# Attention scores from stacked parts of q and k, one fp32r pass, with the stacks made through DRAM

## The chip, the cores and the metric

The kernel runs on 1 core of one Trainium2 chip. The metric is the device time in microseconds (us), the median of several executions; less is better. TensorE multiplies, VectorE (DVE) and ScalarE (ACT) work elementwise, GpSimd (POOL) helps, and SyncE (SP) issues the DMAs. "fp32" below is the ordinary four-byte matmul, which the program runs as two instructions (passes); "fp32r" is the rounded four-byte type, one instruction per matmul.

## The reference

Four residual steps on x (32 sequences, 128 tokens, 128 features): a LoRA adapter, an attention with 16 heads of 8 dimensions over padded keys, a mixture of one chosen and two shared experts, and a mixture of two chosen and three shared experts. The attention, cut to what matters:

```python
q = (query @ Wq + bq).reshape(b, l2, H, DH).transpose(0, 2, 1, 3)
k = (key @ Wk + bk).reshape(b, l1 + l2, H, DH).transpose(0, 2, 1, 3)
score_prev = jnp.einsum('bhqd,bhkd->bhqk', q, k[:, :, :l1]) * SCALE
score_self = (q * k[:, :, l1:]).sum(-1, keepdims=True) * SCALE
score_prev = jnp.where(mask[:, None, None, :], score_prev, -jnp.inf)
weights = jax.nn.softmax(jnp.concatenate([score_prev, score_self], -1), axis=-1)
```

## The kernel before

The 32 sequences go in 8 groups of 4 (index `b`). Everything is held transposed: features on the 128 partitions, tokens along the free dimension, so `q`, `keys` and so on are 128 x 4 x 128. A group passes two pipelines: attention (group `i`) and the two expert layers (group `j = i - 1`), interleaved.

The expert layers are 32 units (`UNITS`). Unit `u` is a first half `f1` (input times wi, into `bank_h`), a relu copy on ScalarE (`h_hi` or `h_ex`, L1141 and L1144), for shared experts a low part `h_lo` on VectorE (L1426), and a second half `f2`. Units 0 to 3 and 12 to 19 use fetched expert weights (`ring`, 6 slots of 512 KB) and fp32 matmuls (L902, L935). The other 20 are shared experts in three fp32r passes for each half (high by high, low by high, high by low; L655, L656, L660).

The order of the work is written out by hand: `START` (first group), `SECOND`, `STEADY` (once for each of t = 2 to 7) and `LAST`. Each map gives at a place like `24.5: [p("proj"), ...]` which attention steps stand behind which unit; `a` is the group t, `p` the group after it, `f` the expert group before it, `l` the one before that. Each engine walks the same lists and takes the steps for which it has a handler, in order, so a waiting instruction holds up all behind it on its engine. At place u+0 a step stands between f1(u) and f2(u-1), at u+0.5 behind f2(u-1).

The attention steps of a group: `lora1`, `lora2`, `split_x`, `split_s` (input in high and low fp32r parts), `proj` (three products of three passes, for keys, k_self and q; ScalarE copies them out; VectorE overwrites padded keys by the first key, which leaves the softmax maximum unchanged), `proj_v` twice, `self` (the self score), then `S(b)` and `M`: scores of all 16 heads of sequence b in 4 PSUM banks, and VectorE's maximum over keys, two reductions of 128 x 1024 for each b. Then `mexp`, `mt`, `m_heads` bring the negated maxima into a form that TensorE can add; `E(b)` (`E_keys` and `E_max`) computes the scores again, transposed, with the maximum subtracted; `X` takes exponentials on ScalarE, two of 128 x 1024 for each b; `AV` multiplies by v; `fin`, `rec`, `att`, `wo` finish.

For S the 128 rows of q are 4 row groups `g` of 32 partitions, each with 4 heads `jj`. VectorE makes `k_heads`, four copies of keys, each masked to one head of every row group, and `q_heads` likewise (128 x 512 each). One matmul per row group then gives four heads:

```python
for g in range(G):
    rows = slice(J * DH * g, J * DH * (g + 1))
    last = nc.tensor.matmul(scores(i, b)[:, g], q[rows, b], k_heads[rows, :, b, :], start=True, stop=True)
```

These are 32-row fp32 matmuls of 512 columns; E_keys is the same with keys as weights and `q_heads` moving. S(0) waits for `dve_k_heads`, S(b) for the maxima of b-1, E(b) for the exponentials of b-1.

SP's queue is one list too: ring fetches (`refill`, at unit u for the slot freed by unit u-2), `load` of x, `load_s`, the store of the output (`mix3`).

## Time and profile before

| | |
|---|---|
| median of 3 runs | 656.72 us (656.62 to 657.64) |
| profiled execution, own time | 656.96 us |
| its span, first to last instruction | 655.2 us |
| TensorE busy, mean granted clock | 97%, 0.989 |
| VectorE, ScalarE, GpSimd busy | 61%, 51%, 21% |
| DMA moved | 61.2 MB, mean 93 GB/s |

Busy time is a share of the span. TensorE's matmuls are pipelined and overlap in the records, so how much one really adds is read from the chain that ended last, in which each piece begins where the one before it ends.

### The profile page before, as it was taken

The numbers are of one execution on the slowest core, as the hardware profiler recorded it, in microseconds if no ns is written. First come the engines' busy times: TensorE is split into PE (matmuls) and PEld (weight loads), VectorE is DVE, ScalarE is ACT, GpSimd is POOL, SyncE is SP. The second block draws the span as 40 slices with busy tenths as digits, with TensorE's granted clock in tenths as the row PEclk, the third lists the DMA queues.
The fourth block names the chain that finished last, engine by engine and source line by source line (L and its number), as shares of the span: only waits on it lengthen the run. The fifth ranks groups of instructions, "written<-read, shape, count | busy, mean of one in ns | idle before, by whom it ended". The sixth has DMA issues, their size and how long they took to land.

```text
span 655.2 us, 12470 instructions
## 1 busy us (share of the span) xinstructions
PE 634.5 (97%) x4662; PEld 476.8 (73%) x4662; DVE 397.9 (61%) x829; ACT 336.4 (51%) x540; POOL 137.7 (21%) x199
## 2 busy tenths in 40 slices
PE   8969999999999999999999999999999999999996
PEld 6447676576787768777687767877687776979785
DVE  5887744874566638665566745676386655542426
ACT  3835375537545374544736375453745447354442
POOL 2211030036002430026002070024300260006000
PEclk9979899999999999999999999999999999999999
DMA  7044042013160313404061131603134040604100
GB/s 276 16 162 165 13 161 99 18 35 126 66 210 1 113 49 138 138 2 144 17 230 47 35 126 65 210 1 108 55 136 139 1 141 5 226 33 146 63 3 17
DMA packets 20147, 61.16 MB, mean 93 GB/s; under 512 B 3380, under 2 KB 3832, under 8 KB 20088
## 3 DMA queue, kind: packets, MB, share of 16 engines
q1 hardware_dynamic: 19224, 60.05, 27.0%
q8 instruction: 38, 0.62, 0.4%
q10 hardware_dynamic: 864, 0.32, 0.2%
q14 instruction: 21, 0.17, 0.1%
HBM read 58.26 MB, written 2.10 MB: 92 GB/s over the span
## 4 chain that ended last, share of the span: by engine, by line
PE 85%; DVE 8%; ACT 4%; issue 2%; POOL 0%; DVEq 0%; ACTq 0%; POOLq 0%
PE banks L902 14%; PE banks L935 13%; PE banks L655 13%; PE banks L660 12%; PE banks L656 11%; PE banks L743 4%; PE banks L852 4%; PE banks L828 3%; DVE m_nat L1361 2%; PE banks L957 2%; ACT m_heads L1090 2%; ACT h_hi L1144 1%; PE banks L727 1%; PE banks L690 1%; PE banks L696 1%
## 5 line engine op out<-in xcount | busy, mean ns | idle before, releaser
L1426 DVE SCALAR_TENSOR_TENSOR h_lo<-banks,h_hi 128x512 fp32r<-128x512 f32 x160 | 110.2, 689 | 130.6 <-ACT h_hi L1144 130.2
L1144 ACT ACTIVATE h_hi<-banks 128x512 fp32r<-128x512 f32 x160 | 95.7, 598 | 107.7 <-PE banks L660 103.7
L902 PEld LDWEIGHTS banks<-x,ring 128*128 128x128 f32 x768 | 94.7, 195 | 21.6 <-issue 11.6
L902 PE MATMUL banks<-x,ring 128*128 128x128 f32 x768 | 104.8, 282 | 1.6 <-DVE x L1515 0.8
L935 PE MATMUL banks<-h_ex,ring 128*128 128x128 f32 x768 | 103.6, 278 | 0.0
L935 PEld LDWEIGHTS banks<-h_ex,ring 128*128 128x128 f32 x768 | 94.5, 192 | 6.2 <-ACT h_ex L1141 2.1
L1361 DVE TENSOR_REDUCE m_nat<-banks 128x8 f32<-128x1024 f32 x64 | 76.5, 1217 | 26.5 <-PE banks L743 25.6
L1141 ACT ACTIVATE h_ex<-banks,wab_g 128x512 f32<-128x512 f32 x64 | 44.0, 688 | 68.0 <-PE banks L902 67.6
L1085 ACT ACTIVATE probs<-banks 128x1024 f32<-128x1024 f32 x64 | 64.4, 1026 | 26.6 <-PE banks L835 25.4
L655 PE MATMUL banks<-x_hi,sh_hi 128*128 128x512 f32 (+1 forms) x168 | 74.1, 441 | 0.0
L655 PE MATMUL banks<-h_hi,sh_hi 128*128 128x512 f32 x160 | 70.1, 438 | 0.4
L660 PE MATMUL banks<-h_lo,sh_hi 128*128 128x512 f32 x160 | 65.4, 408 | 2.0 <-DVE h_lo L1426 1.8
L660 PE MATMUL banks<-x_lo,sh_hi 128*128 128x512 f32 (+1 forms) x168 | 65.0, 387 | 0.0
L656 PE MATMUL banks<-x_hi,sh_lo 128*128 128x512 f32 (+1 forms) x168 | 64.8, 386 | 0.0
L656 PE MATMUL banks<-h_hi,sh_lo 128*128 128x512 f32 x160 | 62.7, 392 | 0.0
L655 PEld LDWEIGHTS banks<-h_hi,sh_hi 128*128 128x128 f32 x160 | 30.0, 187 | 27.4 <-ACT h_hi L1144 11.0
L1144 ACT ACTIVATE h_ex<-banks 128x512 f32<-128x512 f32 x32 | 19.1, 597 | 51.1 <-PE banks L902 51.1
L630 POOL TENSOR_TENSOR kf<-s,k_self 128x256 f32<-128x256 f32 x16 | 11.6, 726 | 158.4 <-DVE k_self L1409 158.4
L592 POOL TENSOR_TENSOR vpad<-v_sb,mask_g 128x128 f32<-128x128 f32 x32 | 15.9, 496 | 133.8 <-ACT v_sb L1070 133.8
L1158 ACT ACTIVATE outs<-banks 128x512 f32<-128x512 f32 x54 | 32.3, 597 | 22.6 <-PE banks L660 16.9
L655 PEld LDWEIGHTS banks<-x_hi,sh_hi 128*128 128x128 f32 x168 | 31.7, 189 | 16.3 <-issue 9.0
L660 PEld LDWEIGHTS banks<-h_lo,sh_hi 128*128 128x128 f32 x160 | 30.0, 188 | 17.2 <-DVE h_lo L1426 11.2
(187 smaller groups left out, 921.3 us busy)
## 6 DMA issues: line engine op xcount, KB each, us to landing
ring<-experts SPq DMA_DIRECT2D x96, 512.0 KB, 4.1
x<-xT SPq DMA_DIRECT2D x8, 256.0 KB, 2.8
s<-sT SPq DMA_DIRECT2D x8, 256.0 KB, 3.6
out<-x SPq DMA_DIRECT2D x7, 256.0 KB, 2.0
ring<-shared SPq DMA_DIRECT2D x3, 512.0 KB, 6.3
outs<-shared SPq DMA_DIRECT2D x2, 512.0 KB, 8.1
wraw<-wqkvo SPq DMA_DIRECT2D x1, 256.0 KB, 5.1
const<-consts ACTq DMA_DIRECT2D x1, 256.0 KB, 5.6
```

The lines of the kernel that those rows point to most:

```text
L655: nc.tensor.matmul(out_ap, a_hi, b_hi, start=start, stop=False)
L656: nc.tensor.matmul(out_ap, a_lo, b_hi, start=False, stop=False)
L660: return nc.tensor.matmul(out_ap, a_hi, b_lo, start=False, stop=stop)
L743: last = nc.tensor.matmul(scores(i, b)[:, g], q[rows, b], k_heads[rows, :, b, :], start=True, stop=True)
L902: last = nc.tensor.matmul(bank[:, cc * P:cc * P + P], ring[:, n % RING, cc * P:cc * P + P], src, start=True, stop=True)
L935: last = nc.tensor.matmul(bank[:, c * P:c * P + P], ring[:, n % RING, F + cc * P:F + cc * P + P], h_ex[:, u % 2, cc], start=(cc == 0 and o ...
L1085: nc.scalar.activation(probs[:, b % 3, two].rearrange("p g j t -> p g (j t)"), exp_banks(i, k), ACT.Exp).then_inc(act_exp, 1)
L1141: nc.scalar.activation(dst, bank_h[u % 2], ACT.Relu, scale=wab_g[:, o - SUMMED, c:c + 1]).then_inc(act_unit, 1)
L1144: nc.scalar.activation(dst, bank_h[u % 2], ACT.Relu).then_inc(act_unit, 1)
L1158: nc.scalar.activation(outs[:, TILE[o]].rearrange("p b t -> p (b t)"), out_bank(j, o), ACT.Copy).then_inc(act_out, 1)
L1361: nc.vector.tensor_reduce(m_nat[:, b, heads], scores(i, b)[:, 2 * half:2 * half + 2].rearrange("p g (j t) -> p (g j) t", j=J), AXX, ALU.ma ...
L1426: nc.vector.scalar_tensor_tensor(h_lo[:, u % 2], bank_h[u % 2], 0.0, h_hi[:, u % 2].bitcast(F32), ALU.max, ALU.subtract).then_inc(dve_lo, 1)
```

## The change

From the second group on, the masked copies are gone. After the projection the masked keys and q are each split into a high and a low fp32r part (`k_high`, `q_high` on ScalarE, `k_low`, `q_low` on VectorE, into the tiles of the input's parts). SP stores the four parts in DRAM (`save`, 4 DMAs of 256 KB) and reads them back (`stack`) into `k_stack` and `q_stack`: in each row group 8 dimensions x 4 rows. k's rows alternate high, low, high, low (2 DMAs, each writes 64 partitions with step 2 from a source read twice); q's are high, high, low, low (4 DMAs of 32 partitions with step 4). A contraction over 32 rows is then the full product of high and low parts for one head. S and E_keys become 16 matmuls of 128 columns each, one fp32r pass. For the DRAM rows to be contiguous (4 heads of one dimension are 8 KB), the columns of Wq and Wk on the chip are ordered block, dimension, head; masks and copies of the setup follow. The first group keeps the old way, its copies now live in the ring's slots 1 to 4, and the fetches into these come later. S(0) moves in the second and third group; the projection of the group after it comes 1.5 units sooner in the steady lists and 0.5 units in `SECOND`.

```diff
 SECOND = among_units(join(
-    {... 2.5: [a("proj"), p("load")],
-     3.5: [f("high_w", 2)], 4: [a("self")], 4.5: [f("split_w", 2)], 5: [a("S", 0), a("M", 0)], 5.5: [a("M", 1)], 6.5: [a("q_heads", 0), a("q_heads", 1)],
-     7: [f("high_w", 3)], 7.5: [f("split_w", 3)], 8: [a("S", 1), a("M", 2)], 8.5: [a("M", 3)], 9.5: [a("q_heads", 2), a("q_heads", 3)],
-     11: [f("hid", 0), a("proj_v", 0), f("logit", 0), a("S", 2), ...
+    {... 2.5: [a("proj"), a("proj_v", 0), p("load")],
+     3: [a("k_high"), a("q_high"), a("k_low"), a("q_low")], 4: [a("self"), a("save")], 4.5: [f("high_w", 2)], 5: [f("split_w", 2)],
+     5.5: [a("stack"), f("high_w", 3)], 6: [f("split_w", 3)], 8: [a("S", 0), a("M", 0)], 8.5: [a("M", 1)],
+     9.5: [a("S", 1), a("M", 2)], 10: [a("M", 3)],
+     11: [f("hid", 0), f("logit", 0), a("S", 2), ...
...
-     27.5: [p("lora2"), p("split_s")], 28: [p("split_x")], 28.5: [p("proj"), p("proj_v", 0), p("proj_v", 1)],
-     29.5: [p("q_heads", 0)], 30: [p("self"), p("q_heads", 1)], 30.5: [p("q_heads", 2)], 31: [p("q_heads", 3)],
-     31.5: [p("S", 0), p("M", 0)]}), started=2)
+     26.5: [p("lora2")], 27: [p("split_s"), p("split_x")], 28: [p("proj"), p("proj_v", 0), p("k_high")],
+     28.5: [p("q_high"), p("k_low"), p("proj_v", 1)], 29: [p("q_low"), p("save")], 30: [p("self"), p("stack")]}), started=2)
+FIRST_SCORES = {
+    0: [f("split2")], 1: [a("S", 0), a("M", 0)], 1.5: [l("hid", 1), a("M", 1), a("S", 1), a("M", 2)],
+    2: [l("logit", 1), a("M", 3), l("soft", 1)], 3: [a("S", 2), a("M", 4)], 3.5: [a("M", 5), l("mix3", 0)],
+    4: [a("S", 3), a("M", 6)], 4.5: [a("M", 7), l("mix3", 1)], 5.5: [a("mexp"), l("mix3", 2)]}
...
 STEADY
-     21.5: [p("lora2")], 22: [p("split_s")], 22.5: [p("split_x")], 24.5: [p("proj"), p("proj_v", 0), p("proj_v", 1)],
-     27: [p("self")], 28: [p("q_heads", 0)], 28.5: [p("q_heads", 1)], 29: [p("q_heads", 2)], 29.5: [p("q_heads", 3)],
-     30: [p("S", 0), p("M", 0)]}))
+     20: [p("lora2")], 20.5: [p("split_s")], 21: [p("split_x")], 23: [p("proj"), p("proj_v", 0), p("k_high")],
+     23.5: [p("q_high"), p("k_low"), p("proj_v", 1)], 24: [p("q_low"), p("save")], 25.5: [p("self"), p("stack")],
+     30: [p("S", 0), p("M", 0)]}
...
-        k_heads = sb("k_heads", [P, J, NB, P])
-        q_heads = sb("q_heads", [P, J, NB, P])
+        k_heads = ring[:, 1:3].rearrange("p n (u b t) -> p (n u) b t", u=J // 2, b=NB)
+        q_heads = ring[:, 3:5].rearrange("p n (u b t) -> p (n u) b t", u=J // 2, b=NB)
+        k_stack = sb("k_stack", [P, J, NB, P], F32R)
+        q_stack = sb("q_stack", [P, J, NB, P], F32R)
...
 SP, split_w
-                for n in ((0,), (1, 2, 3, 4), (RING - 1,), (), ())[e]:
+                if e == 1:
+                    sp.wait_ge(pe_half, 8)
+                for n in ((0,), (1, 2), (RING - 1,), (), ())[e]:
                     fetch(0, n)
+            def first_wo(i, pair):
+                if pair == 0:
+                    sp.wait_ge(pe_st, 5)
+                    fetch(0, 3)
+                    fetch(0, 4)
+            def save(i, _):
+                wait(sp, k_stacked, K_STACKS * (i - 1))
+                wait(sp, act_k_hi, i)
+                sp.dma_start(rows_of(k_parts, 0), flat(x1_hi).bitcast(F32)).then_inc(k_saved, 16)
+                wait(sp, dve_k_lo, i)
+                sp.dma_start(rows_of(k_parts, 1), flat(x1_lo).bitcast(F32)).then_inc(k_saved, 16)
+                wait(sp, q_stacked, Q_STACKS * (i - 1))
+                wait(sp, act_q_hi, i)
+                sp.dma_start(rows_of(q_parts, 0), flat(s2_hi).bitcast(F32)).then_inc(q_saved, 16)
+                wait(sp, dve_q_lo, i)
+                sp.dma_start(rows_of(q_parts, 1), flat(s2_lo).bitcast(F32)).then_inc(q_saved, 16)
+            def stack(i, _):
+                wait(sp, pe_st, 4 * i + 1)
+                wait(sp, k_saved, SAVES * i)
+                for part in range(2):
+                    once = rows_of(k_parts, part).rearrange("(m j) n -> m (j n)", j=J).unsqueeze(1)
+                    sp.dma_start(every(k_stack, part, 2).bitcast(F32),
+                                 once.broadcast_to([G * DH, 2, J * NB * P])).then_inc(k_stacked, 16)
+                wait(sp, q_saved, SAVES * i)
+                for slot in range(4):
+                    sp.dma_start(every(q_stack, slot, 4).bitcast(F32),
+                                 rows_of(q_parts, slot // 2).rearrange("(m j) n -> m (j n)", j=J)).then_inc(q_stacked, 16)
...
             def S(i, b):
                 if b == 0:
-                    wait(pe, dve_k_heads, i + 1)
+                    wait(pe, k_stacked, K_STACKS * i)
+                    wait(pe, q_stacked, Q_STACKS * i)
...
-                for g in range(G):
-                    rows = slice(J * DH * g, J * DH * (g + 1))
-                    last = nc.tensor.matmul(scores(i, b)[:, g], q[rows, b], k_heads[rows, :, b, :], start=True, stop=True)
+                for jj in range(J):
+                    for g in range(G):
+                        rows = slice(J * DH * g, J * DH * (g + 1))
+                        last = nc.tensor.matmul(bank_a[g][:, jj * P:jj * P + P], q_stack[rows, jj, b], k_stack[rows, jj, b],
+                                                start=(jj == 0), stop=(jj == J - 1), skip_group_check=True)
...
 E_keys
-                for g in range(G):
-                    rows = slice(J * DH * g, J * DH * (g + 1))
-                    nc.tensor.matmul(bank_a[g], keys[rows, b], q_heads[rows, :, b, :], start=True, stop=False)
+                for jj in range(J):
+                    for g in range(G):
+                        rows = slice(J * DH * g, J * DH * (g + 1))
+                        nc.tensor.matmul(bank_a[g][:, jj * P:jj * P + P], k_stack[rows, jj, b], q_stack[rows, jj, b],
+                                         start=(jj == 0), stop=False, skip_group_check=True)
...
 ScalarE
+            def k_high(i, _):
+                wait(act, dve_keys, i + 1)
+                wait(act, pe_proj, 5 * i + 1)
+                high(x1_hi[:], keys[:]).then_inc(act_k_hi, 1)
+            def q_high(i, _):
+                wait(act, act_proj, 5 * i + 3)
+                wait(act, pe_proj, 5 * i + 4)
+                high(s2_hi[:], q[:]).then_inc(act_q_hi, 1)
...
 VectorE
-                for jj in range(J if i else J // 2):
-                    last = nc.vector.tensor_scalar(flat(k_heads[:, jj]), flat(keys), head_mask[:, jj:jj + 1], None, ALU.mult)
-                last.then_inc(dve_k_heads, 1)
+                for jj in range(0 if i else J // 2):
...
-            def q_heads_(i, jj):
-                wait(dve, act_proj, 5 * i + 3)
-                wait(dve, pe_st, 4 * i + 1)
-                nc.vector.tensor_scalar(flat(q_heads[:, jj]), flat(q), head_mask[:, jj:jj + 1], None,
-                                        ALU.mult).then_inc(dve_q_heads, 1)
+            def k_low(i, _):
+                wait(dve, act_k_hi, i)
+                wait(dve, pe_proj, 5 * i + 1)
+                low(x1_lo[:], keys[:], x1_hi[:]).then_inc(dve_k_lo, 1)
+            def q_low(i, _):
+                wait(dve, act_q_hi, i)
+                wait(dve, pe_proj, 5 * i + 4)
+                low(s2_lo[:], q[:], s2_hi[:]).then_inc(dve_q_lo, 1)
```

The steady lists' scores (`SCORES`, places 0 to 5.5) are as before. The rest of the diff renames access patterns, adds one reduction to the setup's masks, and makes the next group's key and q copies wait for the low parts of the group before.

## Rows read from the trace of the kernel before

**Rows 1.** The page: busy time of the engines, and the chain that ended last, by engine.
```profile
PE 634.5 (97%) x4662; PEld 476.8 (73%) x4662; DVE 397.9 (61%) x829; ACT 336.4 (51%) x540; POOL 137.7 (21%) x199
...
PE 85%; DVE 8%; ACT 4%; issue 2%; POOL 0%; DVEq 0%; ACTq 0%; POOLq 0%
```
**Rows 2.** Groups by line on TensorE: the score product.
```profile
L743 PE MATMUL banks<-k_heads,q 32*128 32x512 f32 x224 | 32.5, 650 | 0.7 <-DVE m_nat L1361 0.7
```
**Rows 3.** The chain in order of time: start, length (us), what; a steady group.
```profile
209.88 1.07 PE banks L743 x8
210.95 0.44 PE banks L655
211.38 0.23 PE banks L656
...
219.19 1.07 PE banks L743 x8
...
241.92 1.07 PE banks L828 x8
...
277.04 0.89 PE banks L727 x8
...
281.38 0.86 PE banks L732 x2
...
286.37 1.07 PE banks L743 x8
```
**Rows 4.** Timeline of weight loads (PEld) and matmuls of one S, in narrow windows.
```profile
209.80 0.20 PEld L743 LDWEIGHTS banks<-k_heads,q 32*128 32x128 f32 x4 [0.36 <-issue]
...
209.91 0.20 PEld L743 LDWEIGHTS banks<-k_heads,q 32*128 32x128 f32 x4
...
209.81 0.71 PE L743 MATMUL banks<-k_heads,q 32*128 32x512 f32 x4
```
**Rows 5.** Timeline of TensorE: first and ninth of a run of 4-column matmuls.
```profile
601.98 0.25 PE L655 MATMUL banks<-tok_hi,sh_hi 128*128 128x4 f32 x1
...
602.88 0.25 PE L660 MATMUL banks<-tok_lo,sh_hi 128*128 128x4 f32 x1
```
**Rows 6.** Timeline of ScalarE in a steady group.
```profile
231.82 2.55 ACT L1090 ACTIVATE m_heads<-mt,max_mask 128x512 fp32r<-128x512 f32 x4
```
**Rows 7.** Timeline of TensorE's loads: E(1), and the unit after E(3).
```profile
237.71 0.31 PEld L828 LDWEIGHTS banks<-q_heads,keys 32*128 32x128 f32 x8 [0.40 <-ACT probs L1085]
...
247.64 1.53 PEld L902 LDWEIGHTS banks<-x,ring 128*128 128x128 f32 x13 [0.56 <-DVE x L1473]
```
**Rows 8.** Timeline of VectorE: the two reductions of S(1).
```profile
216.49 2.35 DVE L1361 TENSOR_REDUCE m_nat<-banks 128x8 f32<-128x1024 f32 x2 [1.45 <-PE banks L743]
```
**Rows 9.** Groups by line, shapes apart: a masked copy, a low part, a high part.
```profile
L1352 DVE TENSOR_SCALAR q_heads<-q,head_mask 128x512 f32<-128x512 f32 x28 | 12.6, 491 | 0.0
...
L1190 DVE TENSOR_TENSOR x_lo<-x,x_hi 128x512 fp32r<-128x512 f32 x16 | 11.0, 684 | 5.0 <-ACT x_hi L1002 5.0
...
L1002 ACT ACTIVATE s_hi<-s 128x512 fp32r<-128x512 f32 x8 | 5.0, 623 | 0.0
```
**Rows 10.** Timeline of TensorE, second group: projection, self product, S(1).
```profile
53.23 0.50 PE L655 MATMUL banks<-x_hi,w_hi 128*128 128x512 f32 x1 [0.31 <-ACT x_hi L1002]
...
58.85 1.12 PE L732 MATMUL banks<-k_self,hs 128*128 128x512 f32 x2 [0.51 <-DVE k_self L1347]
...
66.97 1.14 PE L743 MATMUL banks<-k_heads,q 32*128 32x512 f32 x8
```
**Rows 11.** DMA issues: KB of each, median us from issue to landing.
```profile
x<-xT SPq DMA_DIRECT2D x8, 256.0 KB, 2.8
...
out<-x SPq DMA_DIRECT2D x7, 256.0 KB, 2.0
```
**Rows 12.** Busy time by window; last: clock, DMA share, GB/s.
```profile
12.00:14.00 2.00, 1.76 (x6) 1.12 (x6) 1.65 (x9) 0.69 (x1) 0.00 (x0) 0.78 1.04 424
...
262.00:264.00 2.00, 2.00 (x12) 1.12 (x11) 0.97 (x3) 0.00 (x0) 0.00 (x0) 1.00 0.91 299
```

More of the change, by code:

```diff
@@ L391, in cond_resid_kernel, with rows_of, every @@
         LATE_CONSTS = [(gv[:], gate_vecs), (g1_sb[:], g1), (g2_sb[:], g2r), (gw1_sb[:], gw1), (gw2_sb[:], gw2r)]
+        SAVES, K_STACKS, Q_STACKS = 2 * 16, 2 * 16, 4 * 16
+        def rows_of(parts, part):
+            cells = parts.rearrange("j s d g b t -> (j s d g b t)")[part * P * NB * P:(part + 1) * P * NB * P]
+            return cells.rearrange("(p n) -> p n", p=P)
+        def every(tile, first, step):
+            return tile[first::step].rearrange("m j b t -> m (j b t)")
         def staged(e):
-            return (ring[:, 0], ring[:, 1], ring[:, RING - 1], outs[:, 2:4].rearrange("p o b t -> p (o b t)"),
+            return (ring[:, 0], outs[:, 0:2].rearrange("p o b t -> p (o b t)"), ring[:, RING - 1], outs[:, 2:4].rearrange("p o b t -> p (o b t)"),
                     outs[:, 4:6].rearrange("p o b t -> p (o b t)"))[e]
@@ L571, in mix_bank @@
                     sp.dma_start(out[j, :, two], x3[:, two]).then_inc(stored, 16)
-            run({"consts": constants, "stage": stage, "split_w": split_w, "load": load, "load_s": load_s,
+            run({"consts": constants, "stage": stage, "split_w": split_w, "first_wo": first_wo, "save": save, "stack": stack, "load": load, "load_s": load_s,
                  "f1": refill, "mix3": mix3, "mix_bank": mix_bank}, sp)
@@ L821, in E_keys @@
                 if b == 0:
-                    wait(pe, dve_q_heads, J * i)
                     wait(pe, dve_max, 8 * (i + 1))
@@ L834, in E_max @@
                     rows = slice(J * DH * g, J * DH * (g + 1))
-                    last = nc.tensor.matmul(bank_a[g], ones[rows], m_heads[rows, :, b, :], start=False, stop=True)
+                    last = nc.tensor.matmul(bank_a[g], ones[rows], m_heads[rows, :, b, :], start=False, stop=True,
+                                            skip_group_check=True)
                 last.then_inc(pe_st, 1)
@@ L1053, in proj @@
                 wait(act, pe_proj, 5 * i + 1)
+                wait(act, dve_k_lo, i - 1)
                 nc.scalar.activation(flat(keys), bank_a[3][:], ACT.Identity, bias=bias[:, 1:2]).then_inc(act_proj, 1)
@@ L1061, in proj @@
                 wait(act, pe_proj, 5 * i + 3)
+                wait(act, dve_q_lo, i - 1)
                 nc.scalar.activation(flat(q), bank_a[2][:], ACT.Identity, bias=bias[:, 0:1]).then_inc(act_proj, 1)
@@ L1180, in _ @@
             run({"natural": natural_, "ones": ones_, "first_k": first_k, "weights": weights, "high_w": high_w, "split_x": split_x, "split_s": split_s, "proj": proj, "proj_v": proj_v,
-                 "self": self_, "m_heads": m_heads_, "mexp": mexp, "pair_exp": pair_exp, "pair_heads": pair_heads, "first_q": first_q, "self_w": self_w, "X": X, "split2": split2,
+                 "self": self_, "m_heads": m_heads_, "mexp": mexp, "pair_exp": pair_exp, "pair_heads": pair_heads, "first_q": first_q, "k_high": k_high, "q_high": q_high, "self_w": self_w, "X": X, "split2": split2,
                  "f1": f1, "f2": f2, "soft": soft, "split3": split3, "tok_h": tok_h,
```

43 lines of the change are left out of this document (29 added, 14 removed).

## The prediction

> **What bounds the kernel now.** I read the page first, for which engine fills the span and which lines carry the chain that ended last [rows 1]. TensorE is busy 97% of 655.2 us and has 85% of the chain, so the time is the sum of what TensorE is given, plus its short waits. The profiled execution took 656.96 us, its span 655.2 us and 1.8 us around it; the median of the runs shown is 656.72 us, so a change of the span can be put on the median as it is.
>
> Next the groups by line, to see what the change touches: the score product S has 224 instructions, which is 7 groups x 4 sequences x 4 head blocks x 2 passes [rows 2]; E_keys has as many. Then the chain in order of time, where a piece's length is what it really adds. From one first S to the next is 286.37 - 209.88 = 76.5 us, a steady group. One S (8 instructions) adds 1.07 us; the first full matmul after it 0.44 us where the next takes 0.23 us [rows 3]. An E_keys (at 241.92) adds the same 1.07 us. Two ordinary fp32 passes over 512 columns take 0.86 us [rows 3], so the four row groups run side by side, and an S is 0.86 us of streaming and 0.21 us of entering and filling the row-tiled array.
>
> **What one product costs after.** 16 matmuls, 4 rounds (one per slot jj) over 4 row groups, 128 columns, one fp32r pass. Streaming: a 512-column fp32r pass is 0.23 us [rows 3], a quarter of it 0.055 us, 4 rounds 0.22 us. But every matmul loads new weights, which before happened twice per row group and now four times. How fast loads go is in the loads' own timeline: the four row groups' loads all start within 0.02 us of 209.80, the second set at 209.91, while the multiplies that began at 209.81 last 0.71 us [rows 4]. So loads of different row groups run together, a load goes behind a running multiply of its own row group, and a set takes 0.11 us. The same 0.11 us is the pace of matmuls of only 4 columns in a row, where there is nothing but loads: (602.88 - 601.98)/8 = 0.11 [rows 5]. A round is then bound by its loads: 4 x 0.11 + 0.21 = 0.65 us, a saving of 0.42 us. Bounds: loads quite hidden, 0.22 + 0.21 = 0.43 us (saves 0.64); load and multiply of a round one after the other, 4 x (0.11 + 0.055) + 0.21 = 0.87 us (saves 0.20); 16 loads in a row, 16 x 0.11 = 1.78 us (loses 0.7). The last is against [rows 4]. That a 128-column fp32r pass streams at the rate of a 512-column one no row shows; at the rate of fp32 it would be 0.86 us again and save nothing. I take 0.65 us, the row nearest in form being the loads of S itself.
>
> The Trainium skill speaks against this: "TensorE: Matmul & The Clock Gate", section on packing small matmuls, says that a weight load overlaps matmuls in flight only when the row group differs. By that rule a round is load, then multiply, a product 0.87 us instead of 0.65 us, and the sum that of rival C. The second set of loads [rows 4] went out while its own row groups multiplied, so this trace disagrees, at least for fp32.
>
> 7 groups x 8 products x 0.42 = 23.5 us off TensorE.
>
> **What of it reaches the end.** Not all. E(0): the chain is mt, four m_heads (2.55 us from 231.82), h_hi, an output copy, h_hi, the two exponentials of E(0) [rows 6], then E(1) at 237.71, whose loads had waited 0.40 us for them [rows 7]. ScalarE is full there from mt on; what E(0) saves, E(1) waits. E(3): the expert unit after it waited 0.56 us for VectorE's mixture [rows 7]; what E(3) saves is lost there. The other six I let through: S(1)'s two reductions begin when it ends and last to 216.49 + 2.35 = 218.84 [rows 8], S(2) starts at 219.19 [rows 3], so the reductions keep the same 0.35 us of room whatever S takes; I take the others to be alike. So 6 x 7 x 0.42 = 17.6 us arrive; if all eight did, 23.5.
>
> **VectorE, ScalarE.** Per group four key copies and four q copies of at most 0.49 us go, two subtractions of 0.68 us come [rows 9]: VectorE gets 8 x 0.49 - 1.37 = 2.5 us shorter at most. ScalarE gets two copies more of 0.62 us [rows 9]. Both lie beside TensorE, which in these units needs 6 x 0.23 = 1.38 us against one h_hi and one h_lo, as long as the copies of [rows 9]; I cost them at nothing for TensorE's own path, but they set when the saves leave. In the second group the key copies were ahead of the self product, for which TensorE waited 0.51 us [rows 10]; that 0.5 us goes, but two more ScalarE copies stand before h_hi there: together taken as 0 (-0.5 to +0.7). Setup: one reduction more on VectorE, +0.2 us. The ring's slots 1 to 4 hold the first group's masked copies, and the fetches into 3 and 4 now wait for that group's last E; the first of these slots is used at unit 3, behind the projection of 53.23 [rows 10]: nothing. SP's queue: in a steady group save (4 DMAs) and stack (6) stand behind the last ring fetch (issued at unit 21) and before the next one at unit 2, so no fetch is delayed; in the second group they stand between fetches whose tiles are used from unit 14 on.
>
> **The new wait.** S(0) now needs k_stack and q_stack. Let t0 be the start of the projection. Before, the value product L727 began at 277.04 after 12 passes of 0.23, so t0 = 274.28, [rows 3]. The keys are there after three passes, t0+0.7. In the new order ScalarE does, at some 0.65 us each, keys, k_self, q, v_self: t0+3.4; k_high 4.0, q_high 4.6, v_sb 5.2, then h_hi of unit 24 5.8; VectorE's h_lo of unit 24 stands ahead of q_low: 6.5, q_low 7.2. SP waits for it before it issues the last save, and the two k loads come only behind, from 7.5. A 256 KB store lands 2.0 us after issue, a 256 KB load 2.8 us [rows 11]: q saved at 9.4, its stack landed at 12.2 at the earliest. By bytes: 2.1 MB from 7.5, before data flow some 1.5 us (an estimate: 2.0 and 2.8 us less 0.9 us for 256 KB at 299 GB/s), and 424 GB/s in the best burst of the trace or 299 GB/s in a steady one [rows 12]: 5.0 to 7.0 us, landing at 14.0 to 16.0. I take 14.7.
>
> TensorE reaches S(0) after 12 passes (2.8 us), L727 0.89, self 0.86 [rows 3], and 7 first and 7 second halves of shared units at 0.69 (9.7): t0+14.2. Stall 0.5 us in each of the five steady hand-overs (groups 3 to 7): 2.5 us. For the third group S(0) stands behind 8 such halves (5.5) and two expert halves (8 passes of 128 columns as in L727, 0.89 each): t0+11.9 and f2(31)'s wait, stall 2.5 us. In the second group, S(0) moves from unit 5 to 8; t0 is 53.23, unit 8 (then S(1)) was at 66.97 with one S of 1.07 in between, and the value product (0.7) now comes ahead of it: 66.6, t0+13; the transfers meet 2 MB of ring fetches and a load of x: landing at t0+15.5, stall 2.5 us [rows 10]. Together 7.5 us; bounds 0 and, at 3 us or more everywhere, over 21.
>
> **Sum.** -17.6 + 7.5 + 0.2 = -9.9: 656.96 - 9.9 = 647.1 for the profiled execution, 646.8 for the median. I say 647.
>
> **Rivals.**
> A, the forecast: 641 to 652.
> B, more comes through: the transfers are in time, or loads hide better. 23.5 us and no stall gives 633; 0.64 each on 42 products and 7.5 us of stall gives 637.5. For: the burst rate of 424 GB/s. Against: the two waits of [rows 7].
> C, load and multiply of a row group don't overlap (or fp32r at 128 columns is slower): 0.20 each on 42 is 8.4, less 7.7: 656.0. For: no fp32r row with 128 columns. Against: [rows 4].
> D, the other side: the stacks come late. Its place is S(0), where TensorE stands in order with f2(29) and all after it. A group nets 6 x 0.42 = 2.5 us, so it decides once the landing is past t0+16.7 in the steady groups (-17.6 + 5 x 2.5 + 5.0 = 0). The parts are written through DRAM and read back at once, into 32 or 64 of 128 partitions with a step; no row shows that form. At t0+17.5 it is 5 x 3.3 + 5.5 + 4.5 = 26.5 us of stall less 17.6: 665.6; at 17.0, 662. Even the best burst of [rows 12] lands where S(0) stands, so any further delay counts in full.
> E, a 128-column round costs as fp32 or more: product unchanged or longer, 656.7 + 7.7 = 664.4 and up. Against: [rows 4, 5].
> That the change does nothing is excluded, since the products are replaced.
>
> **Chances.** A 0.40, B 0.20, C 0.12, D 0.20, E 0.08. A measurement of this kernel tells about 0.2% (1.3 us) from no change. Faster: A, B, a third of C and a quarter of D: 0.69; same, out of C and D: 0.08; slower: the rest of D and C, and E: 0.23. The range takes in B to 632 and D to 663; below and above lie about 2 in 10. A's own range is 641 to 652.
>
> **What would show it.** S and E_keys lines: sixteen instructions adding 0.65 us in the chain (0.43, 0.87 or 1.07 tell B, C, E). E(1)'s loads waiting about 0.8 us for ScalarE's exponentials, the unit after E(3) about 1 us for VectorE's mixture. TensorE's first load of each first S waiting 0.5 us for the q stack's DMA, 2.5 us in the second and third group; the q stack's last landing at t0+14.7. A steady group of 76.5 - 2.5 + 0.5 = 74.5 us. The prediction is wrong if that wait is over 2.5 us, if a round isn't 0.11 us, or if the self product or h_hi wait behind the added ScalarE copies.

## The result and the profile after

The changed kernel takes 674.18 us (median of 4 executions, 672.62 to 676.93), the kernel before 656.67 us beside it (656.34 to 657.64): a ratio of 1.027 with an interval of 1.023 to 1.030. It is 17.5 us slower. I had forecast 647 us, with a range of 632 to 663. The profiled execution took 674.62 us, its span 672.7 us.

The page of the changed kernel, beside [rows 1]: TensorE's busy time, the granted clock in 40 slices (tenths), and the chain by engine.
```profile
PE 625.6 (93%) x5110; PEld 499.7 (74%) x5110; DVE 386.1 (57%) x788; ACT 342.4 (51%) x554; POOL 138.8 (21%) x199
...
PEclk8979679996999999998989999999999899999899
...
PE 78%; DVE 9%; ACT 6%; issue 5%; DMA 2%; SPq 0%; POOL 0%; DVEq 0%; ACTq 0%; POOLq 0%
```
TensorE's busy time fell by 9 us although the span grew by 17.5, so TensorE is idle 26 us more; "issue" and DMA grew from 2% to 7% of the chain. What it waits for stands at the score product, here the groups by line, beside [rows 2]:
```profile
L806 PE MATMUL banks<-k_stack,q_stack 32*128 32x128 f32 x448 | 20.3, 300 | 23.1 <-issue 21.0 <-DVE m_nat L1446 2.1
L892 PE MATMUL banks<-q_stack,k_stack 32*128 32x128 f32 x448 | 18.7, 283 | 0.0
```
The first number behind the last bar is TensorE's idle time ahead of S: 23.1 us, of which 21.0 is the wait for the stacks. It shows as "issue" where nothing in the records names the releaser. The chain in order of time at the fifth S(0), beside [rows 3]:
```profile
302.56 1.44 issue
304.00 0.67 PE banks L806 x16
304.67 0.43 PE banks L716
305.10 0.23 PE banks L717
...
306.58 0.43 PE banks L716
...
310.11 0.60 PE banks L806 x16
```
Three things are to be seen. A product adds 0.60 to 0.67 us where it added 1.07, as forecast. Ahead of S(0) stands a wait of 1.44 us. And from 306 us on, a 512-column pass adds 0.43 us in place of 0.23: the windows (last columns: granted clock, DMA share, GB/s) show why.
```profile
300.00:301.00 1.00, 1.00 (x5) 0.77 (x5) 0.57 (x1) 0.90 (x2) 0.00 (x0) 1.00 1.00 385
301.00:302.00 1.00, 1.00 (x6) 0.81 (x5) 0.29 (x2) 0.70 (x2) 0.00 (x0) 1.00 1.00 410
302.00:303.00 1.00, 0.56 (x3) 0.12 (x1) 0.53 (x1) 0.40 (x1) 0.00 (x0) 1.00 0.77 311
303.00:304.00 1.00, 0.00 (x0) 0.03 (x1) 0.69 (x1) 0.20 (x1) 0.00 (x0) 1.00 0.08 33
304.00:305.00 1.00, 1.00 (x18) 0.89 (x19) 0.29 (x1) 0.00 (x0) 0.00 (x0) 1.00 0.08 16
305.00:306.00 1.00, 1.00 (x6) 0.76 (x5) 0.94 (x1) 0.00 (x0) 0.00 (x0) 0.88 0.00 0
306.00:307.00 1.00, 1.00 (x4) 0.81 (x3) 0.00 (x0) 0.38 (x1) 0.00 (x0) 0.50 0.00 0
```
The DMA engines are full to 302 us, TensorE stands still to 304, and 2 us later its clock is at 0.50 (1.2 of 2.4 GHz). The wait was over by then; the clock is a second price, on top of the wait. Not every wait has it: of the five steady hand-overs only this one and the last (1.54 us) are followed by a fall, the longest (1.79 us) is not, and a third fall, at 336 us, stands behind a gate, where TensorE had not waited for a stack.

The waits for the stack are 9.64 us in the second group, 3.75 in the third and 1.60, 1.44, 1.26, 1.79 and 1.54 in the steady hand-overs, 21.0 together. SyncE's timeline shows what is late. First the steady hand-over, then the second group:
```profile
292.24 0.33 SPq L562 DMA_DIRECT2D k_parts<-x_hi  x1
...
295.35 0.32 SPq L569 DMA_DIRECT2D q_parts<-s_lo  x1
295.76 1.21 SPq L576 DMA_DIRECT2D k_stack<-k_parts  x2
297.41 2.55 SPq L580 DMA_DIRECT2D q_stack<-q_parts  x4
```
```profile
57.95 0.43 SPq L562 DMA_DIRECT2D k_parts<-x_hi  x1
...
59.44 1.03 SPq L569 DMA_DIRECT2D q_parts<-s_lo  x1
62.31 2.61 SPq L599 DMA_DIRECT2D ring<-experts  x2
65.03 1.27 SPq L576 DMA_DIRECT2D k_stack<-k_parts  x2
66.35 2.99 SPq L580 DMA_DIRECT2D q_stack<-q_parts  x4
```
In the steady hand-over the projection starts at 288.04 (t0), the last save leaves at t0+7.3, the q stack is issued from t0+9.4 to t0+11.9 and lands at about t0+15.9; TensorE is at S(0) at t0+14.5. In the second group (t0 is 52.26) the saves have left by 60.5, but the stack stands in SyncE's queue behind two ring fetches, and these behind VectorE's split of a shared weight. The chain there, in order of time:
```profile
62.63 1.14 DVE sh_lo L1268
...
64.58 0.34 SPq L599
...
65.03 0.64 SPq L576
...
65.72 6.97 DMA k_stack<-k_parts
72.69 2.57 issue
75.26 0.86 PE banks L806 x8
```
k is there at 72.7 and the last of q 2.6 us later, so the stack is whole only 23 us behind t0, and TensorE had come to S(0) at 65.62. The transfers themselves (KB of each, median us from issue to landing, beside [rows 11]):
```profile
k_stack<-k_parts SPq DMA_DIRECT2D x14, 512.0 KB, 4.5
q_stack<-q_parts SPq DMA_DIRECT2D x28, 256.0 KB, 4.5
...
k_parts<-x_hi SPq DMA_DIRECT2D x7, 256.0 KB, 2.0
```

**Where the time went.** A fixed mark in each group, the first gate matmul (gate bank from g_sb), tells in which group time is lost. The first column is its place in the second group, the following are the distances to the next one, in us; the last column is the half clock, summed over windows of 1 us as twice the missing share of the granted clock. Each row is one profiled execution. The place in the second group holds some scatter of the setup: the projection there starts between 51.9 and 53.7 us in these ten executions.

| kernel | 2nd | to 3rd | to 4th | 5th | 6th | 7th | 8th | last | to the end | us at half clock |
|---|---|---|---|---|---|---|---|---|---|---|
| before | 75.9 | 90.5 | 76.5 | 76.5 | 76.5 | 76.5 | 76.5 | 57.8 | 48.5 | 14.8 |
| after | 86.4 | 97.2 | 75.5 | 76.4 | 76.5 | 75.7 | 76.5 | 58.0 | 50.5 | 53.2 |
| no transfers | 76.5 | 88.2 | 73.9 | 73.8 | 75.3 | 75.2 | 75.1 | 59.3 | 49.0 | 29.4 |
| filler | 85.6 | 98.1 | 75.2 | 75.3 | 75.6 | 75.5 | 75.3 | 58.0 | 49.1 | 26.3 |
| stack ahead of fetches | 84.0 | 97.6 | 76.8 | 75.7 | 76.2 | 76.7 | 75.6 | 57.9 | 49.1 | 42.2 |
| k alone read back | 83.0 | 93.0 | 73.8 | 73.9 | 75.6 | 75.2 | 75.3 | 59.3 | 49.1 | 46.5 |
| later S(0) | 80.7 | 95.0 | 74.0 | 74.0 | 75.3 | 75.4 | 75.4 | 59.3 | 49.0 | 46.5 |
| from the 4th, place 31 | 76.3 | 90.0 | 74.2 | 75.3 | 75.4 | 75.3 | 75.4 | 58.0 | 48.7 | 27.6 |
| from the 4th, place 30.5 | 76.0 | 90.7 | 74.0 | 76.3 | 74.9 | 73.9 | 75.5 | 57.9 | 48.7 | 23.8 |
| from the 4th, place 30 | 75.3 | 90.0 | 75.5 | 75.6 | 77.8 | 75.6 | 75.9 | 58.0 | 48.7 | 15.7 |

Of the 17.5 us, 17.2 are lost ahead of the third group's mark (10.5 and 6.7). The five steady distances together gain 1.9 us, and the end loses 2.2 (the clock is at half from 630 to 634).

### The profile page after: what moved, and what is told of

Its sections match the earlier page's. It is cut to its first block, busy times and chain, and to the rows that moved or that the text cites. A ratio compares the mean times of both kernels' runs of the same rounds, so it can differ in the third digit from the quotient of the medians.

```text
span 672.7 us, 13447 instructions
## 1 busy us (share of the span) xinstructions
PE 625.6 (93%) x5110; PEld 499.7 (74%) x5110; DVE 386.1 (57%) x788; ACT 342.4 (51%) x554; POOL 138.8 (21%) x199
## 4 chain that ended last, share of the span: by engine, by line
PE 78%; DVE 9%; ACT 6%; issue 5%; DMA 2%; SPq 0%; POOL 0%; DVEq 0%; ACTq 0%; POOLq 0%
PE banks L968 14%; PE banks L1001 13%; PE banks L716 12%; PE banks L721 11%; PE banks L717 11%; PE banks L918 3%; PE banks L806 3%; DVE m_nat L1446 2%; PE banks L1023 2%; DMA k_stack<-k_parts 2%; ACT m_heads L1158 2%; ACT h_hi L1222 1%; ACT outs L1236 1%; PE banks L751 1%; PE banks L788 1%
## 5 line engine op out<-in xcount | busy, mean ns | idle before, releaser
L1222 ACT ACTIVATE h_hi<-banks 128x512 fp32r<-128x512 f32 x160 | 95.7, 598 | 102.3 <-PE banks L721 98.1
L968 PE MATMUL banks<-x,ring 128*128 128x128 f32 x768 | 108.6, 289 | 2.6 <-DVE x L1558 1.0
L968 PEld LDWEIGHTS banks<-x,ring 128*128 128x128 f32 x768 | 98.7, 202 | 12.7 <-issue 6.0
L1001 PE MATMUL banks<-h_ex,ring 128*128 128x128 f32 x768 | 105.6, 281 | 0.0
L1001 PEld LDWEIGHTS banks<-h_ex,ring 128*128 128x128 f32 x768 | 96.3, 195 | 7.4 <-issue 3.1
L1446 DVE TENSOR_REDUCE m_nat<-banks 128x8 f32<-128x1024 f32 x64 | 76.7, 1219 | 40.0 <-PE banks L806 39.5
L721 PE MATMUL banks<-h_lo,sh_hi 128*128 128x512 f32 x160 | 67.1, 419 | 2.5 <-DVE h_lo L1511 2.4
L717 PE MATMUL banks<-h_hi,sh_lo 128*128 128x512 f32 x160 | 64.4, 403 | 0.0
L1236 ACT ACTIVATE outs<-banks 128x512 f32<-128x512 f32 x54 | 32.2, 597 | 38.5 <-PE banks L721 26.3
L653 POOL TENSOR_TENSOR vpad<-v_sb,mask_g 128x128 f32<-128x128 f32 x32 | 15.7, 490 | 137.4 <-ACT v_sb L1138 137.4
L806 PE MATMUL banks<-k_stack,q_stack 32*128 32x128 f32 x448 | 20.3, 300 | 23.1 <-issue 21.0
```

What stands on the lines that cost most here:

```text
L717: nc.tensor.matmul(out_ap, a_lo, b_hi, start=False, stop=False)
L721: return nc.tensor.matmul(out_ap, a_hi, b_lo, start=False, stop=stop)
L806: last = nc.tensor.matmul(bank_a[g][:, jj * P:jj * P + P], q_stack[rows, jj, b], k_stack[rows, jj, b], start=(jj == 0), stop=(jj == J - 1) ...
L968: last = nc.tensor.matmul(bank[:, cc * P:cc * P + P], ring[:, n % RING, cc * P:cc * P + P], src, start=True, stop=True)
L1001: last = nc.tensor.matmul(bank[:, c * P:c * P + P], ring[:, n % RING, F + cc * P:F + cc * P + P], h_ex[:, u % 2, cc], start=(cc == 0 and o ...
L1222: nc.scalar.activation(dst, bank_h[u % 2], ACT.Relu).then_inc(act_unit, 1)
```

## The experiments

My theory after the result: the products are as cheap as forecast, and what undoes them is the wait for the stack, mostly in the second and third group, together with the clock that falls behind it. The rivals: the small products or the extra copies cost more than the chain shows; or the clock alone is the loss. Times are medians beside the kernel before on the same chip (656.0 in the first four runs, 656.3 in the next three, 656.9 in the last). Each is the changed kernel with the edit shown, cut to what matters.

**1. No transfers.** k_stack and q_stack are filled once by ScalarE; all seven groups multiply them, nothing is saved or read back.
```
 def save(i, _):
+    return
 def stack(i, _):
+    return
 ...
-    wait(pe, k_stacked, K_STACKS * i)
-    wait(pe, q_stacked, Q_STACKS * i)
+    wait(pe, act_fill, 2 * J)
```


> The changed kernel without its DRAM transfers: no save and no stack. k_stack and q_stack are filled once in the first group, by eight copies of x1 on ScalarE before its first expert unit, so the scores are those of x1 with itself; every S and E_keys keeps its form, 16 fp32r matmuls of 32 x 128. Theory W (the products save what was forecast, and the waits at S(0) and the half clock behind them took it): the 21.0 us of waits at the first S, 2 us of VectorE waits behind them and most of the 15.3 us lost at half clock go, 674.2 - 36 = 638 us, between 635 and 641; a steady group takes about 74 us. Rival P (the new products save little, or the added ScalarE and VectorE steps cost what they save): 652 to 657 us, as before the change.


Measured: 647.82 us (647.38 to 650.04), ratio 0.988 (0.986 to 0.990). The transfers with all that hangs on them cost 26 us. Rival P is out, but theory W's 635 to 641 was missed as well, by 7 us: of the half clock 29.4 us are left, twice what the kernel before has. TensorE's waits ahead of S in this run:
```profile
L808 PE MATMUL banks<-k_stack,q_stack 32*128 32x128 f32 x448 | 18.8, 285 | 2.7 <-DVE m_nat L1453 2.7
```
A steady distance without a fall of the clock is 73.8 or 73.9 us, 2.6 less than before: that is the saving of the products, for which I had 6 x 0.42 = 2.5. The other steady distances are 75.1 to 75.3, and in each of them, and in the last (59.3), the clock falls right behind the gate:
```profile
313.00:314.00 1.00, 1.00 (x9) 0.73 (x8) 0.17 (x1) 0.26 (x1) 0.00 (x0) 0.89 0.00 0
314.00:315.00 1.00, 1.00 (x21) 0.89 (x25) 0.44 (x3) 1.00 (x3) 0.00 (x0) 0.50 0.02 8
```
So one such fall costs 1.2 to 1.5 us of a group, and it comes here without any wait for a stack.

**2. Filler.** 38 passes of 512 columns ahead of the second group's S(0), 15 ahead of the third's, 6 ahead of each later one, into a bank that S overwrites: TensorE is busy while it waits.
```
+    wait(pe, act_self, i + 1)
+    wait(pe, act_proj, 5 * i + (3 if i == 1 else 5))
+    for _ in range({1: 38, 2: 15}.get(i, 6)):
+        nc.tensor.matmul(bank_a[1], w_hi[:, 1], sh_hi[:, 0, 0:512], start=True, stop=True)
     wait(pe, k_stacked, K_STACKS * i)
     wait(pe, q_stacked, Q_STACKS * i)
-    wait(pe, act_self, i + 1)
-    wait(pe, act_proj, 5 * i + (3 if i == 1 else 5))
```


> The changed kernel with filler on TensorE while it waits for the stacks at each S(0): 38 passes of 512 columns in the second group, 15 in the third, 6 in the others (0.23 us each, into a free bank), nothing else changed. Theory W: the waits stay as they are, but TensorE is busy in them, so the granted clock stays whole behind S(0): of the 15.3 us lost at half clock about 12 come back, 660 to 664 us. Rival Q (the clock fell for another reason, such as the DMA traffic or the row-tiled products themselves): the half clock stays, 674 us or a little more.


Measured: 672.94 us (669.45 to 675.5), ratio 1.027 (1.025 to 1.029); its profiled execution, with a span of 667.7 us, is the shortest of the four. Half clock went from 53.2 to 26.3 us, and none is left in the steady groups. Their distances became even, 75.2 to 75.6 where the changed kernel has 76.4 to 76.5 with a fall and 75.5 to 75.7 without. In the second group S(0) came 1.2 us later (76.46 for 75.26; this execution is 1.15 us later at the projection already), the gate 0.8 us earlier:
```profile
76.46 0.67 PE L808 MATMUL banks<-k_stack,q_stack 32*128 32x128 f32 x16 [1.05 <-DMA q_stack<-q_parts]
...
85.61 0.80 PE L1025 MATMUL banks<-outs,g_sb 128*128 128x4 f32 x6 [0.78 <-ACT outs L1238]
```
From S(0) to the gate is 9.15 us against 11.16: the half clock costs 2.0 us there. This also names the releaser that "issue" hid: the last of the q stack. The profiled execution's span is 5.0 us shorter than the changed kernel's, but the median, 672.94, is not lower by more than the scatter, and theory W had said 660 to 664: by its time this run lies at rival Q's 674, by its clock with theory W, since the half clock right behind every S(0) went. The other three executions have a lower mean granted clock than the profiled one (0.976 for 0.981) and are 3 to 6 us longer; where theirs fell was not kept. So this run shows that keeping TensorE busy keeps the clock up, and that the clock is the smaller part of the loss; the wait, which the filler leaves, is the larger.

**3. The stack ahead of the fetches**, second group only.
```
-     4: [a("self"), a("save")], ... 5.5: [a("stack"), f("high_w", 3)],
+     4: [a("self"), a("save"), a("stack")], ... 5.5: [f("high_w", 3)],
```


> The changed kernel with one step moved: in the second group SP takes the stack right behind the save, ahead of the fetch that waits for VectorE's low part of the shared weights and of two refills. Theory W with the queue as cause of the second group's long wait: the k loads are issued at about 62 instead of 65.0 us and have fewer ring fetches ahead of them, the wait of 9.6 us falls to 4 to 6 us, and one half-clock period less: 667 to 670 us. Rival R (the bytes bound it, wherever they stand in the queue): wait 8 us or more, 673 to 675 us.


Measured: 671.66 us (671.04 to 671.83), ratio 1.023 (1.022 to 1.025). The two fetches now leave last:
```profile
64.29 1.27 SPq L576 DMA_DIRECT2D k_stack<-k_parts  x2
65.99 2.39 SPq L580 DMA_DIRECT2D q_stack<-q_parts  x4
69.17 1.55 SPq L599 DMA_DIRECT2D ring<-experts  x2
```
```profile
72.62 1.12 PE L806 MATMUL banks<-k_stack,q_stack 32*128 32x128 f32 x16 [6.04 <-issue]
```
Here the execution runs 1.0 us later (TensorE is at S(0) at 66.58, 65.62 before the edit), and still the stack is issued 0.7 us earlier and S(0) starts 2.6 us earlier: 6.0 us of wait for 9.6. The queue's order was worth 3.6 us of the wait, and the mark comes 2.4 us earlier, 3.4 counted from the projection. The wait is at the upper end of theory W's 4 to 6 us, the time 1.7 us above its 667 to 670; rival R, a wait of 8 us or more, is out for the second group. The rest is the path itself, as the chain says (start, length, what):
```profile
59.39 4.81 DMA k_parts<-x_lo
...
64.97 4.58 DMA k_stack<-k_parts
69.55 3.07 issue
```
A save of 256 KB takes 4.8 us here, beside the ring's fetches, where the median of all is 2.1, and the read of k 4.6.

**4. A later S(0)**: place 31 in the steady groups, 10 in the second, 2 in the third; q_low ahead of h_lo, stack right behind save.
```
 ... (SECOND and FIRST_SCORES: S(0) at 10 and at 2, stack behind save)
-     23.5: [p("q_high"), p("k_low"), p("proj_v", 1)], 24: [p("q_low"), p("save")], 25.5: [p("self"), p("stack")],
-     30: [p("S", 0), p("M", 0)]}
+     23.5: [p("q_high"), p("k_low"), p("q_low"), p("proj_v", 1)], 24: [p("save"), p("stack")], 25.5: [p("self")],
+     31: [p("S", 0), p("M", 0)]}
```


> Everything against the wait: stack right behind save in all groups, q_low ahead of h_lo of unit 24, and S(0) later (second group at place 10, third at place 2 of its list, the others at 31). Theory W: a steady S(0) has 1.4 us more room and the q stack lands 1 us sooner, so no wait is left there and no half clock; 0 to 2 us of wait in the second and third group. Near the kernel without transfers, plus 2 to 5 us: 640 to 646 us, faster than both kernels. Rival R (transfers hold TensorE up in other ways, by the shared DMA engines): 655 us or more.


Measured: 659.62 us (657.25 to 660.51, 7 executions), ratio 1.005 (1.003 to 1.006). Theory W's 640 to 646 was missed by 14 us, and the time lies where rival R had it. But what rival R says is not so in the steady groups: the waits are gone, and the distances, 74.0 and 75.3 to 75.4, are within 0.3 us those of the kernel without transfers. 14.6 us are won, and the second and third group still lose 9.3 us on the kernel before. There the wait has turned into others:
```profile
L805 PE MATMUL banks<-k_stack,q_stack 32*128 32x128 f32 x448 | 19.6, 293 | 10.5 <-DVE m_nat L1445 7.0 <-issue 3.4
```
Of the stack's wait 3.4 us are left, but four S's now stand in fewer units, and S(1) to S(3) wait 7.0 us for VectorE's maxima, which are taken bank by bank before the next S may write. The half clock is 46.5 us, hardly less than the changed kernel's 53.2.

**5. Bytes or latency: k alone read back.** q_stack is filled once, its four loads a group are left out.
```
-    wait(sp, q_saved, SAVES * i)
-    for slot in range(4):
+    for slot in range(0):
 ...
-    wait(pe, q_stacked, Q_STACKS * i)
+    wait(pe, act_fill, J)
```


> q_stack is filled once ahead of the second group, its four DMAs a group are left out (the scores are those of x1 in place of q); q is still split and saved, and k still saved and stacked. Theory 1 (the stacks come late because of their bytes: k's two and q's four share the engines at 356 to 397 GB/s and all end together, some 5 us behind their issue): half the bytes end 2.3 to 2.6 us earlier, the waits for the stack fall from 9.6, 3.75 and five of 1.4 to about 7, 1.3 and none (8 in all for 21), and the time to 657 to 662. Theory 2 (they come late by the chain of save, wait and issue, whatever the bytes): k's stack was issued first, so that the waits fall by less than 1 us each and the time is 667 or more.


Measured: 661.78 us (659.93 to 662.85), ratio 1.008 (1.007 to 1.010). The waits for the stack fall from 21.0 to 8.2 us and the time lies in theory 1's 657 to 662:
```profile
L805 PE MATMUL banks<-k_stack,q_stack 32*128 32x128 f32 x448 | 20.1, 298 | 10.4 <-DMA k_stack<-k_parts 8.2 <-DVE m_nat L1449 2.1
```
The fifth S(0) has no wait any more. In the second group 6.85 us remain with k alone; the chain, then TensorE's timeline:
```profile
65.34 6.71 DMA k_stack<-k_parts
```
```profile
72.10 1.12 PE L805 MATMUL banks<-k_stack,q_stack 32*128 32x128 f32 x16 [6.85 <-DMA k_stack<-k_parts]
```
But theory 1's reason, that k's and q's loads share the engines and all end together, is not what these rows show. k's last load takes 6.7 us here and took 6.97 in the changed kernel, with q's loads behind it; in the third group it is 5.1 for 4.9. k did not get faster. What went is the tail of q, which landed 2.6 us behind k in the second group and 2.8 in the third. The edit takes away both its bytes (1 MB, an estimate of 2.6 us at the 400 GB/s of the windows above) and SyncE's time to issue its four loads (2.4 to 3.0 us), so it can't tell these two apart. The wait for k that is left is the late issue behind the fetches and k's own transfer.

**6, 7, 8. Stacks from the fourth group on.** The second and third group keep masked copies and fp32 products in the order of the kernel before. The runs at place 31 and 30.5 differ in the place of S(0) alone; both have q_low ahead of the save and the stack right behind it, as experiment 4. The run at place 30 has the changed kernel's own steady list, in which q's loads leave about 1 us later.
```
+FIRST = 3
     def S(i, b):
         if b == 0:
-            wait(pe, k_stacked, K_STACKS * i)
-            wait(pe, q_stacked, Q_STACKS * i)
+            if i < FIRST:
+                wait(pe, dve_k_heads, i + 1)
+            else:
+                wait(pe, k_stacked, K_STACKS * (i - FIRST + 1))
+                wait(pe, q_stacked, Q_STACKS * (i - FIRST + 1))
```


> The second and third group keep the masked copies and their fp32 products, with the schedule of the kernel before (their copies are rounded to fp32r, because they lie in the stacks' memory; the products over them stay fp32). Only from the fourth group on are parts saved, stacked and multiplied in one pass; there q_low goes ahead of the save, the stack stands right behind the save, and S(0) stands at place 31. Theory (the loss of the change lies in the second and third group, where the stack comes late and the clock falls behind the wait; the steady groups do gain): the third group's gate as before less the 1.0 us of the setup, 165.4 in place of 175.7 in the version with the later S(0), and from there as that version: a span of 658.1 - 10.3 = 647.8, a time of about 649, 1.1% under the kernel before (646 to 651). Rival (the steady groups gain nothing by themselves, the waits or the half clock only move into the fourth group, which now has the first stack): 654 or more.

> As the run with the fourth group first, but with the changed kernel's own steady schedule: q_low and the save as there, stack behind self, S(0) at place 30. Theory: from the third group's gate on as the changed kernel, 489.1 us (183.6 to 672.7), behind a gate at 165.4: a span of 654.5, a time of about 656, the same as before; so the changed kernel's 18 us lie ahead of that gate, and its waits of 1.3 to 1.8 us with what the clock loses behind them eat up the whole saving of the steady groups. Rival (the loss of the second and third group is one that every first stack brings): the fourth group shows a wait of over 3 us and the time is 660 or more.

> As the two runs that stack from the fourth group on, with q_low ahead of the save as in the first of them, and S(0) half a place earlier, at 30.5. Theory 1 (each steady group's time is its work, 73.9 us, plus the wait for the stack, plus about 1.5 us wherever the clock fell to half): TensorE comes to S(0) some 1.3 us earlier than at place 31, which had no wait for the stack, and waits about 0.5 us; with the clock falling in four of the groups as at 31 the time is 650 to 652, without that it is 645 to 647. Theory 2 (only the wait counts, the clock nothing): 2.5 us above the version at place 31, 651 to 653, whatever the clock did.


Measured: place 31: 649.31 us (647.7 to 650.34), ratio 0.988 (0.986 to 0.990). Place 30: 655.06 us (653.32 to 657.38, 12 executions), ratio 0.998 (0.997 to 0.999). Place 30.5: 649.71 us (647.7 to 651.36), ratio 0.989 (0.987 to 0.991). Forecast had been 649, 656 and, by theory 1, 645 to 652. The first is the fastest version of this study that computes the whole result, 7.0 us under the kernel before and 25 under the changed one (in the second and third group with rounded copies, as its expectation says). The fourth group, now the first with a stack, has no long wait of its own (1.47 us at place 30), so the loss is not one that any first stack brings: it hangs on the second and third group's orders. At place 30 the five waits are back, at 30.5 there are three small ones:
```profile
PE banks L816 <- issue: 9.6, 5, 2.8
```
```profile
PE banks L816 <- issue: 2.2, 3, 1.1
```
(The columns: us in total, times, longest.) At place 31 TensorE waits for VectorE's maxima instead:
```profile
PE banks L816 <- DVE m_nat L1470: 2.5, 5, 0.6
...
PE banks L816 <- issue: 0.3, 1, 0.3
```
The five steady distances of the table add up to 380.4 us at place 30, 375.6 at 31 and 374.6 at 30.5. Theory 1 of the run at 30.5 makes them of the work, 5 x 73.9, of the waits for the stack (9.6, 0.3 and 2.2) and of 1.3 us for each fall of the clock in them (one, four and two): 380.4, 375.0 and 374.3, within 0.6 us of all three. VectorE's 2.5 us at place 31 do not come on top. By the waits for the stack alone place 31 would be 9.3 us ahead of place 30; it is 4.8 ahead, and the clock makes the difference. Theory 2's 651 to 653 for the run at 30.5 was missed. The median there, 649.7, lies between theory 1's two ranges, 645 to 647 without falls and 650 to 652 with four, as its two falls lie between none and four. The falls were counted after the runs and not set by them, and in one execution each. The four executions at place 31 alone show two kinds: 650.3 us with a mean clock of 0.978 to 0.979, 647.7 and 648.3 with 0.986.

## Why the prediction was wrong

**What bounds the kernel, and what a product costs: right.** 0.60 to 0.67 us for 16 matmuls, forecast 0.65 from 4 x 0.11 + 0.21. An fp32r pass of 128 columns doesn't cost more than its share of one of 512, which rivals C and E needed. The loads of one product in the changed kernel:
```profile
310.03 0.53 PEld L806 LDWEIGHTS banks<-k_stack,q_stack 32*128 32x128 f32 x16
```
One load is 0.19 to 0.20 us, so the last of 16 starts 0.34 us behind the first, three rounds of 0.11. A multiply lasts 0.28 to 0.30 us, so each round's loads go out while the round before multiplies in the same row groups. The Trainium skill's rule that a weight load overlaps matmuls only of another row group ("TensorE: Matmul & The Clock Gate", packing small matmuls) gave an estimate of 0.87 us in the prediction; this trace disagrees with it again, by these rows and by the 0.60 to 0.67 us of the product.

**What of it reaches the end: right in the steady groups, not in the second.** E(0) gave nothing (E(0) to E(1) 3.69 us without transfers, 3.74 before), E(3) a part (from the gate to the expert unit behind E(3) 4.55 us for 4.72). But not by the wait I named: E(1)'s loads wait 0.38 us for the exponentials, not 0.8, since the m_heads ahead of E(0) hold it up already. 2.6 us arrive in a steady group, 2.5 was the forecast. In the second group nothing arrives (its mark is 0.6 us later without transfers, 0.3 of it at the projection already), where I had counted its share. The setup gave 1.0 us in place of my +0.2 in the profiled execution (its last output product, on kf, starts at 41.14 for 42.16). Most of that is no effect of the change: with the same setup that product starts at 42.03 in experiment 2 and at 41.91 in experiment 3.

**"Together 7.5 us": wrong, this is the step that failed.** The waits are 21.0 us, nearly three times the term. In the sum they alone would give 656.96 - 17.6 + 21.0 + 0.2 = 660.6 us, still inside the range; that the time left the range takes the half clock as well, the next step. Rival D had said that the stacks come late, but put 16.5 of its 26.5 us of waits into the steady groups, for a landing at t0+17.5. There they landed at t0+15.9, and the large wait is in the second group. By parts:
- Steady: 0.5 us each forecast, 1.26 to 1.79 measured. TensorE arrives at t0+14.5 (forecast 14.2). The landing is at t0+15.9, not 14.7. The time of the saves was right (last one t0+7.3, forecast 7.2 to 7.5). I took 424 GB/s; the reads moved 385 to 410 at a full share, but SyncE spent 3.8 us to issue the six DMAs, the last leaving at t0+11.9, and from issue to landing each took 4.5 us. The issuing stood at nothing in the forecast, and the path pays for a landing twice, 2.0 to 2.3 us for a save and 4.5 for a read. "DMA: Bandwidth & Descriptors" of the Trainium skill (anatomy of one DMA, there for DMAs that GpSimd issues) puts about 2.0 us of fixed cost on each DMA, most of it the receipt of the last write, with the bytes on top, by its fit an estimate of 2.6 us for 256 KB. The saves here, which SyncE issues, are a little below that: 2.0 to 2.3 us with their bytes.
- Third group: 2.5 forecast, 3.75 measured. The hand-over is nearly as in the steady groups: the projection starts at 134.99, k is issued at t0+8.5 (t0+7.7 there), and S(0) starts at t0+16.9. S(0) stands nearer: TensorE is there at t0+13.1, where I had 11.9.
- Second group: 2.5 forecast, 9.64 measured. I wrote that save and stack "stand between fetches whose tiles are used from unit 14 on" and asked only whether they delay the fetches. I did not ask the reverse. The stack stood behind two fetches that stood behind VectorE, and it was read beside them (3.6 us together, experiment 3); and a save that I took to land in 2.0 us needs 4.8 there.

**The half clock: missing from the sum.** Every wait was priced at its own length. In and behind the long waits, and behind two of the five short ones, the clock went to 0.50; summed over 1-us windows the busy time lost to it is 20.9 us in place of 5.6. Experiment 2 prices it directly: 2.0 us in the second group, about 1 us in a steady one (75.2 to 75.6 for 76.4 to 76.5). The Trainium skill, "TensorE: Matmul & The Clock Gate", in the section on a second failure mode, tells of a kernel whose TensorE often idles briefly between groups of matmuls and whose clock goes back and forth between the two levels; this trace agrees: at 306 us the clock falls behind a pause of 1.44 us and is whole again at 310.

**The sum again**, with measured terms: 14.8 us off by the products where no clock falls (no transfers: 646.3 less four falls of 1.4 is 640.7, 14.5 under 655.2, and its projection stood 0.3 us later), 1.0 off by the setup of this execution, 21.0 us of waits, 15.3 us of clock: +20.5. Measured is +17.5, 3.0 us less. One reason is on record: the count of the lost clock says more than the clock costs. With the filler it fell from 20.9 to 10.5 us, while the execution behind the projection got only 6.1 us shorter (614.3 for 620.4). What a faster TensorE gains is in part lost again in other waits, and how it is shared out between VectorE and ScalarE I did not separate.

What stays open is what decides a fall of the clock: waits of 1.44 and 1.54 us had one behind them, those of 1.60 and 1.79 us had none. The stretch at the gate is the same work in the versions with S(0) at 30 and at 31; at 31 the clock falls behind it in four groups, at 30 in none of the five (its one fall, at 364, is behind a wait of 2.8 us for the stack). Windows of the version at 31:
```profile
315.00:316.00 1.00, 0.91 (x19) 0.69 (x18) 0.00 (x0) 0.60 (x1) 0.00 (x0) 1.00 0.00 0
...
318.00:319.00 1.00, 1.00 (x28) 1.00 (x22) 0.59 (x4) 1.00 (x3) 0.00 (x0) 0.50 0.00 0
```

## What to carry to other kernels

For data that goes out and comes back before its use, add up the whole path: the last producer, every DMA ahead of it in the issuing queue and what those wait for, the time of issuing itself, two landings, and who shares the engines; and ask of every queue both what the new work delays and what delays it. Compare its landing with the consumer's arrival in each group apart, since the first groups have orders of their own, and keep the old path where the new one can't be in time: here that turned 2.7% slower into the time of the kernel before (0.998), and with S(0) one unit later and an earlier save into 1.2% less. Where the bounding engine is TensorE, price a pause above its own length, as here the clock stood at half for some microseconds behind the long ones and some of the short ones; removing a pause and removing work are not worth the same.

## What the runs showed of the hardware that I had not expected

Sixteen load and multiply pairs of 32 rows and 128 columns in fp32r take 0.60 to 0.67 us, four row groups side by side, though each row group reloads its weights four times. Six reads of 2 MB into every second or fourth partition run at 385 to 410 GB/s, as fast as nearly any transfer here, but are 4.5 us from issue to landing each when issued together. The granted clock fell to half behind pauses of 1.44 and 1.54 us (not behind those of 1.60 and 1.79), and in the runs without such waits also behind the gate, where the records show TensorE busy for 0.91 to 1.00 of each microsecond ahead of the fall, with short products of 4, 12 and 128 columns among it.
